# Scaling the experts' block output by row on ScalarE instead of on the vector engine

## The diff under test

`zt` now holds the block's output times residual scale and weight, `py * (w * rsc)`, written by ScalarE. The vector engine prepares `gain = w * rsc` and `own_share = 1 + w` a round ahead (two operations on 128x4), and forms `yb = x * own_share + zt`. `zt`, `gain` and `own_share` have two buffers each. On ScalarE the scaling of k-3 comes first in round k.

```diff
+            def scaled(j):
+                act.wait_ge(s["gains_ready"], j + 1)
+                act.wait_ge(s["y_done"], j + 1)
+                after(act, s["y_ready"], j - 1)
+                for q in range(Q):
+                    m = act.activation(zt[j % 2][:, q, :], py[:, q, :], ACT.Identity, scale=gain[j % 2][:, q:q + 1])
+                m.then_inc(s["py_read"], 1)
+
-            for k in range(-1, n2 + 1):
+            for k in range(-1, n2 + 3):
+                if k >= 3:
+                    scaled(k - 3)
                 if k + 1 < n2:
                     act.wait_ge(s["x_turned"], k + 2)
...
-                if k >= 1:
+                if 1 <= k <= n2:
                     act.wait_ge(s["h_turned"], k)
...
-                    v.wait_ge(s["y_done"], j + 1)
-                    for q in range(Q):
-                        m = v.scalar_tensor_tensor(zt[:, q, :], py[:, q, :], par[:, 4, j * Q + q:j * Q + q + 1],
-                                                   xb[j % XB][:, q, 0:D], ALU.mult, ALU.add)
-                    m.then_inc(s["py_read"], 1)
                     v.wait_ge(s["py_read"], j + 1)
                     for q in range(Q):
-                        m = v.scalar_tensor_tensor(yb[j % YB][:, q, 0:D], zt[:, q, :], xb[j % XB][:, q, D + 1:D + 2],
-                                                   xb[j % XB][:, q, 0:D], ALU.mult, ALU.add)
+                        m = v.scalar_tensor_tensor(yb[j % YB][:, q, 0:D], xb[j % XB][:, q, 0:D], own_share[j % 2][:, q:q + 1],
+                                                   zt[j % 2][:, q, :], ALU.mult, ALU.add)
...
                     v.sem_inc(s["y_ready"], 1)
+                i = k - 2
+                if 0 <= i < n2:
+                    v.wait_ge(s[f"xb_loaded{i % XB}"], 16 * Q * (i // XB + 1))
+                    v.tensor_scalar(own_share[i % 2][:], xb[i % XB][:, :, D + 1], 1.0, None, ALU.add)
+                    v.tensor_tensor(gain[i % 2][:], xb[i % XB][:, :, D + 1], par[:, 4, i * Q:(i + 1) * Q], ALU.mult).then_inc(s["gains_ready"], 1)
```

More of the change, by code:

```diff
@@ L1439, in l1_experts @@
         gl = [sb(f"gl{i}", [P, FC, Q * P]) for i in range(2)]
-        zt = sb("zt", [P, Q, D])
+        zt = [sb(f"zt{i}", [P, Q, D]) for i in range(2)]
+        own_share, gain = [sb(f"own_share{i}", [P, Q]) for i in range(2)], [sb(f"gain{i}", [P, Q]) for i in range(2)]
         yb = [sb(f"yb{i}", [P, Q, RESULT_ROW]) for i in range(YB)]
@@ L1456, in l1_experts @@
             "h_turned", "gl_ready", "y_done", "y_ready", "y_out0", "y_out1", "y_out2",
-            "yg_loaded0", "yg_loaded1", "yg_loaded2", "weight_chain", "z_chain", "padded", "py_read", "yn_ready", "yp_ready", "x_written", "x_shifted")))
+            "yg_loaded0", "yg_loaded1", "yg_loaded2", "weight_chain", "z_chain", "padded", "py_read", "yn_ready", "yp_ready", "x_written", "gains_ready", "x_shifted")))
         block = c.enter_context(nc.Block())
```

## What the kernel has to compute

```python
def expert(W1, B1, G, Bt, W2, B2, rsc):
    hh = xr @ W1 + B1
    hh = jax.nn.gelu(_ln(hh, G, Bt), approximate=False)
    return (hh @ W2 + B2) * rsc + xr
outs = jax.vmap(expert)(w1, b1, ln_g, ln_b, w2, b2, res_scale)
sel = jnp.take_along_axis(outs.transpose(1, 0, 2), chosen[:, None, None], axis=1)[:, 0]
moe = sel * jnp.sum(wts, axis=-1, keepdims=True)
return _ln(x + moe.reshape(b, s, d), n2_g, n2_b)
```

## Baseline

| | us |
|---|---|
| median of 3 runs (3753.2 to 3756.99) | 3754.32 |
| profiled execution | 3755.86 |
| its span | 3753.5 |
| PE busy in the span | 3186.0 (85%) |
| vector engine (DVE) busy | 2736.9 (73%) |
| ScalarE (ACT) busy | 1810.0 (48%) |
| GpSimd (POOL) busy | 463.3 (12%) |
| `zt` of the first expert stage: first to last start | 2291.6 to 2433.7 |
| `zt` of the second expert stage: first to last start | 3542.4 to 3684.3 |

### Profiler output for the unedited kernel

The page is one execution under the profiler, slowest core; times in us unless marked ns, Lnnn a source line. Parts: engine busy times, 40 slices in busy tenths (PEclk is TensorE's granted clock), DMA queues, the critical chain, the costliest instruction groups (busy, mean ns, idle before and its releaser), DMA issues. The chain is left out here.

```text
span 3753.5 us, 65889 instructions
## 1 busy us (share of the span) xinstructions
PE 3186.0 (85%) x18091; PEld 2247.6 (60%) x18091; DVE 2736.9 (73%) x7413; ACT 1810.0 (48%) x3859; POOL 463.3 (12%) x600
## 2 busy tenths in 40 slices
PE   4999999898999997899999748826669999995591
PEld 3666666555666665677777545525447777764361
DVE  5777777666777776777777566869967777777386
ACT  2333433353333332577777625543337777773363
POOL 0000000000000000000000062400010000004341
PEclk8999999898999998999999858868879999995695
DMA  4334333002333332111100112120001100001223
GB/s 126 114 108 117 108 113 114 19 0 92 114 112 115 108 115 77 23 22 22 22 21 21 34 50 57 48 52 0 0 20 23 22 21 21 21 18 50 58 59 105
DMA packets 192133, 219.73 MB, mean 59 GB/s; under 512 B 36394, under 2 KB 118002, under 8 KB 191986
## 3 DMA queue, kind: packets, MB, share of 16 engines
q1 hardware_dynamic: 177058, 197.36, 18.6%
q0 software_dynamic: 12800, 19.31, 1.6%
q10 hardware_dynamic: 2128, 1.37, 0.2%
HBM read 165.53 MB, written 26.15 MB: 51 GB/s over the span
## 5 line engine op out<-in xcount | busy, mean ns | idle before, releaser
L467 ACT ACTIVATE silu_f<-pg_f 128x512 f32<-128x512 f32 x512 | 306.4, 598 | 727.3 <-PE pg_f L402 726.7
L493 DVE TENSOR_TENSOR gated_f<-silu_f,pu_f 128x512 f32<-128x512 f32 x512 | 350.9, 685 | 278.1 <-PE pu_f L402 197.3
L451 PE MATMUL po_f<-hid_f,wd 128*128 128x512 f32 x1024 | 523.7, 593 | 1.0 <-DVE hid_f L501 0.8
L1299 DVE TENSOR_REDUCE nmax_g2a<-p_g2a 128x2 f32<-128x512 f32 x512 | 343.8, 688 | 88.0 <-PE p_g2a L1087 83.6
L1299 DVE TENSOR_REDUCE nmax_g1a<-p_g1a 128x2 f32<-128x512 f32 x512 | 343.7, 688 | 86.0 <-PE p_g1a L1087 81.7
L501 DVE TENSOR_TENSOR hid_f<-gated_f,wide_f 128x512 f32<-128x512 f32 x512 | 354.4, 692 | 42.5 <-DVE biased_f L550 7.7
L400 PE MATMUL pg_f<-xTh_f,wgh 128*128 128x512 f32 x512 | 367.9, 719 | 0.0
L1228 ACT ACTIVATE probs_g2a<-p_g2a 128x512 f32<-128x512 f32 x512 | 292.8, 598 | 129.6 <-PE p_g2a L1077 125.8
L1228 ACT ACTIVATE probs_g1a<-p_g1a 128x512 f32<-128x512 f32 x512 | 292.6, 598 | 127.2 <-PE p_g1a L1077 123.4
L1077 PE MATMUL p_g2a<-qD_g2a,kT_g2a 128*128 128x512 f32 x512 | 243.1, 476 | 6.2 <-ACT probs_g2a L1228 1.1
L1077 PE MATMUL p_g1a<-qD_g1a,kT_g1a 128*128 128x512 f32 x512 | 242.4, 474 | 5.8 <-ACT probs_g1a L1228 1.4
(11 more groups left out here) (507 smaller groups left out, 6684.7 us busy)
## 6 DMA issues: line engine op xcount, KB each, us to landing
wide_f<-wrow_f SPq DMA_DIRECT2D x1024, 128.0 KB
qD_g1a<-qT_g1a SPq DMA_DIRECT2D x256, 48.0 KB
qD_g2a<-qT_g2a SPq DMA_DIRECT2D x256, 48.0 KB
xb_g1e<-moe_sorted SPq DMA_DIRECT2D x72, 66.0 KB, 1.9
xb_g2e<-moe_sorted SPq DMA_DIRECT2D x72, 66.0 KB, 1.8
yg_g1e<-moe_result SPq DMA_DIRECT2D x8, 520.0 KB, 3.9
yg_g2e<-moe_result SPq DMA_DIRECT2D x8, 520.0 KB, 3.9
out_dram<-X SPq DMA_DIRECT2D x1, 4096.0 KB, 15.9
```

What stands on the lines that cost most here:

```text
L451: pe.matmul(po[:], K.wd[:, p, :], hid[p % HB][:], start=(p == 0), stop=(p == pairs - 1)).then_inc(s["down_done"], 1)
L467: act.activation(silu[p % 2][:], pg[p % 2][:], ACT.Silu).then_inc(s["silu_done"], 1)
L493: v.tensor_tensor(gated[p % 2][:], silu[p % 2][:], pu[p % 2][:], ALU.mult).then_inc(s["gated_done"], 1)
L1299: v.tensor_reduce(nmax[:, :, h], p1[h % 2][:], AX.X, ALU.max, negate=True).then_inc(s["nmax_done"], 1)
```

## A guess before measuring

The prediction took the ring of ScalarE's hn and scaling with the vector engine's round as the bound: 1.97 us more per round, 2 x 15 x 1.97 = 59 us, giving 3813 us, range 3800 to 3832.

## Measured

New time over old: 1.0169, so slower.

| | median, us | runs, us | ratio to before |
|---|---|---|---|
| before | 3755.47 | 3753.2 to 3756.99 (4) | |
| changed | 3817.26 | 3809.53 to 3830.61 (4) | 1.0169 (95% interval 1.0136 to 1.0201) |

The changed kernel is slower by 62 us, and its runs lie 21 us apart where those of before lay 4 us apart. The profiled execution took 3822.77 us, 67 us more than that of before.

The account below looks back on a forecast made before the run.

Parts of the forecast that it names:

- mechanism: Expert stage: hn and the scaling stand in series with the vector engine's round; slower, chance 0.93.
- The size of the cycle: Expert-stage round: yb to nmr 6.62 us, to hn 0.20, hn 1.93, scaling 1.5, hand-over 0.05, together 10.3 us against 8.33.
- the 1.5 that were taken from the gelu's pace: ScalarE's four 128x128 scalings in a round: about 1.5 us, at the pace of gl, 2.91 us for eight.
- TensorE off the cycle at an unchanged clock: Expert stage: TensorE gets slack of about 2 us in a round, so it doesn't set the cycle at an unchanged clock.
- The way to the other side: Expert stage: scaling done before the vector engine needs it, rounds lose only TensorE's 0.24 us wait; 3747 us; faster, chance 0.04.
- the two small operations: Vector engine, end of an expert-stage round: two tiny operations on 128x4 come in; no separate size given.

## Looking back

### Why the prediction was right, and where its sum was not

The prediction was 3813 us, slower, and 3817.26 us was measured. Direction and mechanism hold; that the number came out so close is luck, as two errors of opposite sign cancelled.

**The main cause.** On ScalarE the scaling of one block group was put right behind the normalising of the hidden rows of the group two rounds younger (`hn`), and `hn` waits for the end of the vector engine's round, whose next round in turn waits for the scaling. Two engines that had worked side by side now take turns, and the round grows from 8.32 to 9.90 us. With the scaling moved ahead of `hn` (and its factor `gain` made a round earlier, as that needs), with all operations kept on the engines that the change gave them, the kernel took 3744.35 us instead of 3817.26. The kernel before, with nothing but a wait of the vector engine for `hn`, had rounds of 10.00 us at the full clock and took 3835.52 us. So it is the order, and neither the added work on ScalarE nor the new operations.

**The size of the cycle: too large.** The prediction summed 10.3 us for a round. It took 9.90: from the start of `hn` to the start of the scaling 1.82 us instead of 1.93, as the scaling starts before the last `hn` has ended, and from there to the vector engine's `yb` 1.27 us instead of 1.55, as four scalings of 128x128 take 1.16 us and not the 1.5 that were taken from the gelu's pace. So a round grew by 1.58 us and not 1.97, and 30 rounds bring 47 us and not 59. With TensorE's idle time filled with useless transposes, so that the clock lengthened no round, the kernel took 46.9 us more than before.

**TensorE off the cycle at an unchanged clock: the condition failed.** The prediction saw about 2 us of slack for TensorE in a round and put a lower clock only into the range. TensorE idled 1.5 us in each round, and from time to time its granted clock fell to half. Where that lasted for a whole round, TensorE's own round took 13.92 us, longer than the 9.90 of the other two, and TensorE set the cycle. That gave 16 us in the profiled execution. The transposes that filled the gap took these stretches away: the kernel became faster by 15 us, though TensorE did more work, and its runs lay 10 us apart instead of 21.

**The way to the other side.** The prediction's rival was that the scaling is done before it is needed, with 3747 us. With the scaling ahead of `hn` that is what happened, at 3744.35 us; in the change as it stands the order of the program rules it out. It does so twice: the scaling stands behind `hn`, and its factor `gain` is written 0.69 us after `nmr`. The prediction counted the two small operations at the end of the vector engine's round only as work, and not as something that the scaling waits for. That cost nothing here, as the scaling started 1.32 us after `gain` was there.

### What to carry to other kernels

When work moves to an engine that has time to spare, look at what stands before it in that engine's program, and follow the wait of that neighbour: a ring of two engines costs the sum of their pieces, however idle both are. The place to insert it is the stretch in which the engine idles while the one that will need the result is still busy (here between the gelu and `hn`), and its inputs have to be made in time for that (here `gain` a round earlier). And where TensorE is nearly full, new idle time in each round can cost twice: once as idle time, and once more when its clock falls to half and it becomes the bound.

### What the hardware showed

The granted clock of TensorE fell in the middle of a stage that never left it idle for more than about 1.6 us at a time. In the changed kernel it stood at 1.00 from 2346 to 2366 with 16.55 of 20 us busy in pieces, and from 2406 to 2446 it stood at 0.50 though TensorE was busy for all 40 us. With the gaps halved to about 0.75 us by useless transposes it stood at 1.00 from 2316 to 2416 and from 3570 to 3710. The Trainium skill ("TensorE: Matmul & The Clock Gate", section "A second HAM failure mode: psum-queue depth-cycling") tells of a kernel whose short, frequent idle spells between groups of matmuls make the clock swing between half and full; the traces agree, with swings at gaps of 1.5 us in each 9.9 us and none at 0.75 us.

Idle time before a matmul also understates what is to be gained there. In the kernel before, TensorE's wait for `hn` showed as 0.24 us in one round; with the scaling ahead of `hn` the round became 0.46 us shorter (7.86 for 8.32), with TensorE doing the same matmuls. These are the first and the last matmuls into `ph` in that round, and then, from the kernel with the scaling ahead of `hn`, the same with `pT` behind them:

```profile
2364.39 0.28 PE L1571 MATMUL ph_g1e<-b_moe,ones_moe 3*128 x1
...
2367.11 0.70 PE L1573 MATMUL ph_g1e<-w_g1e,xT_g1e 128*128 x2
```

```profile
2363.19 0.28 PE L1572 MATMUL ph_g1e<-b_moe,ones_moe 3*128 x1
...
2365.92 0.70 PE L1574 MATMUL ph_g1e<-w_g1e,xT_g1e 128*128 x2
...
2366.45 1.04 PE L1584 MATMUL pT_g1e<-ident,hn_g1e 128*128 128x128 f32 x8
```

From the first matmul into `ph` to `pT` it took 2368.05 - 2364.39 = 3.66 us before and 2366.45 - 2363.19 = 3.26 us there. The ends of matmuls are modelled in the profile: before, `pT` started 0.24 us after the end given for the last matmul into `ph` (2367.81), and with the scaling ahead of `hn` it started 0.17 us before that end (2366.62). The idle time shown left this part out.
